# Masking the fourth score bank on VectorE in the last nine attention tiles

### What does this kernel compute?

```python
x = x + attn(layernorm(x), Wq, Wv, q_norm_w, v_norm_w)
x = x + ffn(layernorm(x), Wg, W1, W2, W3, Ws1, Ws2, Ws3)

def attn(X, ...):                      # H = 16, d = 16
    K = X.reshape(B, L, H, d)
    Q = rms_norm_multihead((X @ Wq.T).reshape(B, L, H, d), q_norm_w)
    V = rms_norm_multihead((X @ Wv.T).reshape(B, L, H, d), v_norm_w)
    W = jnp.cumsum(jnp.einsum('blhd,blhe->blhde', K, V), axis=1)
    return jnp.einsum('blhd,blhde->blhe', Q, W).reshape(B, L, D)
```

### Which lines change?

In the tiles 23 to 31 VectorE masks the bank with index 1 as it does the other three, between its masks of the banks 3 and 2. ScalarE's copy and GpSimd's mask are left out for these tiles, and the counts that TensorE waits for follow.

```diff
--- before.py
+++ after.py
@@ -93,11 +93,13 @@
     NG = T // TG
     assert D == 256 and d == 16 and F == 128 and FS == 256 and E == 32
 
+    LONE = NT - 9
+
     def banks_copied(t):
-        return t
+        return min(t, LONE)
 
     def banks_masked(t):
-        return 3 * t
+        return 3 * t + max(t - LONE, 0)
 
     def mixed(j):
         return j >= NU
@@ -480,7 +482,7 @@
                     scatter(a, 0)
                 if (a := tile_of(9)) is not None:
                     scatter(a, 1)
-                if (a := tile_of(2)) is not None:
+                if (a := tile_of(2)) is not None and a.t < LONE:
                     pool_wait(S["s_copied"], banks_copied(a.t) + 1)
                     v = s_sb[:, 1].rearrange("p g r l -> p (g r) l")
                     pool.affine_select(out=v, in_=v, compare_op=ALU.is_ge, fill=0.0, base=0,
@@ -550,7 +552,7 @@
                     wait(act, S["prob_done"], a.p - 1)
                     act.activation(ex[:, a.pb, 1, :], lg[:, a.pb, 1, :], ACT.Exp, bias=nmx[:, a.pb, 1:2], scale=1.0,
                                    accum_out=se[:, a.pb, 1:2]).then_inc(S["exp_done"], 1)
-                if (a := tile_of(3)) is not None:
+                if (a := tile_of(3)) is not None and a.t < LONE:
                     copy_scores(a, 1)
                 if (a := tile_of(2)) is not None:
                     wait(act, S["qT_ps"], a.t + 1)
@@ -1110,6 +1112,8 @@
                 if (a := tile_of(4)) is not None:
                     wait(dve, S["x2_done"], a.t + 1)
                     dve.bn_stats(st2[:], xall[:, a.t, :]).then_inc(S["stats2"], 1)
+                if (a := tile_of(3)) is not None and a.t >= LONE:
+                    mask_scores(a, 1)
                 if (a := tile_of(3)) is not None:
                     mask_scores(a, 2)
                 if (a := tile_of(4)) is not None:
```

### What did one profiled run look like?

How to read it: one execution, slowest core, us unless ns; L and a number is a source line. 1 busy time by engine, 2 the same in 40 slices (tenths; PEclk the granted TensorE clock), 3 DMA queues, 4 the chain that set the end, 5 groups by cost and what they waited for, 6 DMA issues and landing times.

```text
span 677.4 us, 17659 instructions
## 1 busy us (share of the span) xinstructions
PE 595.0 (88%) x4793; PEld 399.5 (59%) x4793; DVE 365.9 (54%) x1353; ACT 372.0 (55%) x1258; POOL 332.6 (49%) x367
## 2 busy tenths in 40 slices
PE   6999888888888899865489999999999999978997
PEld 3556555555555555522267877788878877543554
DVE  7789666676666775623342323233333333762687
ACT  3788665666665666422005665666566655542443
POOL 5102544555445554537403655565555555334993
PEclk9999887887888887877789999999999999987999
DMA  8993343334334333339225766666656655434998
GB/s 259 305 306 149 128 163 141 141 124 150 131 142 171 141 133 122 110 105 338 87 59 153 212 201 192 199 173 189 178 173 180 179 173 157 134 100 166 411 408 295
DMA packets 65084, 123.25 MB, mean 182 GB/s; under 512 B 9824, under 2 KB 44000, under 8 KB 64992
## 3 DMA queue, kind: packets, MB, share of 16 engines
q1 hardware_dynamic: 47824, 78.07, 37.0%
q0 software_dynamic: 13056, 39.86, 15.9%
q10 hardware_dynamic: 4112, 4.19, 1.8%
HBM read 58.49 MB, written 63.60 MB: 180 GB/s over the span
## 4 chain that ended last, share of the span: by engine, by line
PE 78%; issue 7%; DVE 6%; another core or an unknown queue 3%; ACT 2%; SPq 2%; ACTq 1%; DMA 1%; POOL 0%; DVEq 0%; POOLq 0%
PE pS L965 16%; PE pQV L830 10%; PE pS L981 8%; PE pS L797 7%; PE pS L743 7%; PE pO L890 6%; PE pQV L947 2%; PE pO L871 2%; PE pT L947 2%; PE pO L805 2%; PE pQV L759 2%; PE pT L776 2%; PE pO L759 2%; PE pT L819 2%
## 5 line engine op out<-in xcount | busy, mean ns | idle before, releaser
L499 POOL DMA_INDIRECT ys<-gsh,dst x144 | 138.5, 962 | 147.9 <-ACT gsh L666 104.4
L471 POOL DMA_INDIRECT xs<-xg,posi x128 | 124.3, 971 | 91.7 <-DVE xg L1213 60.4
L965 PE MATMUL pS<-w,after_a 128*128 x512 | 133.6, 383 | 2.9 <-ACT after_a L649 2.2
L965 PEld LDWEIGHTS pS<-w,after_a 128*128 128x128 f32 x512 | 87.2, 190 | 12.7 <-issue 5.2
L981 PE MATMUL pS<-w,after_a 128*128 x256 | 77.0, 383 | 0.0
L830 PE MATMUL pQV<-w 128*128 128x512 f32 x128 | 71.5, 687 | 0.5 <-ACT w L537 0.5
L1077 DVE TENSOR_TENSOR w<-pS,tri 128x512 f32<-128x512 f32 x96 | 65.0, 679 | 8.0 <-PE pS L797 7.8
L665 ACT CAST dst<-xg 128x1 int32 x128 | 24.6, 193 | 78.7 <-PE pS L981 44.6
L797 PE MATMUL pS<-w 32*128 32x256 f32 x512 | 52.7, 464 | 11.1 <-issue 10.8
L666 ACT ACTIVATE gsh<-pS,xg 128x256 f32<-128x256 f32 x128 | 60.8, 475 | 0.2 <-issue 0.2
L486 POOL TENSOR_SCALAR_AFFINE_SELECT w<-w 128x512 f32<-128x512 f32 x32 | 20.5, 640 | 82.3 <-ACT w L531 82.1
(11 more groups left out here) (222 smaller groups left out, 1131.4 us busy)
## 6 DMA issues: line engine op xcount, KB each, us to landing
xg<-xs SPq DMA_DIRECT2D x128, 160.0 KB
ys<-gsh SPq DMA_DIRECT2D x32, 512.0 KB
w<-ys SPq DMA_DIRECT2D x32, 512.0 KB, 15.2
w<-in_L_ffn_W ACTq DMA_DIRECT2D x1, 4096.0 KB
out<-xall SPq DMA_DIRECT2D x14, 256.0 KB, 6.3
xs<-padrow SPq DMA_DIRECT2D x32, 80.0 KB
xg<-xs SPq DMA_DIRECT2D x32, 80.0 KB
ys<-gsh,dst POOLq DMA_INDIRECT x144
```

The lines of the kernel that those rows point to most:

```text
L471: pool.indirect_dma_start(out=xs, out_offset=bass.IndirectOffsetOnAxis(ap=posi[:, a.r8, k:k + 1], axis=0), in_=xr[:, a.r8, :], in_offset=N ...
L499: pool.indirect_dma_start(out=ys, out_offset=bass.IndirectOffsetOnAxis(ap=dst[:, j % 8:j % 8 + 1], axis=0), in_=y[:, j % 8, :], in_offset= ...
L965: last = pe.matmul(pS[a.b][:, 0:2 * F], xgT[:, a.b, k, :], w13_of(e, k), start=(k == 0), stop=(k == KC - 1))
```

### What were the times without the change?

| | |
|---|---|
| time, median of 3 runs | 674.62 us (672.07 to 674.93) |
| the profiled execution, time | 679.12 us |
| the profiled execution, span | 677.4 us |
| mean granted TensorE clock | 0.934 |
| TensorE matmul busy | 595.0 us (88%) |
| VectorE busy | 365.9 us (54%) |
| ScalarE busy | 372.0 us (55%) |
| GpSimd busy | 332.6 us (49%) |

### Faster or slower?

Slower: a run takes 2.3% more time than it did.

The changed kernel took 692.31 us (median of 10 runs, 687.05 to 700.73) against 675.72 us (10 runs, 672.07 to 678.93). The ratio is 1.0228, with a 95% interval of 1.0192 to 1.0265: slower, clear of the noise, by some 15.4 us (0.0228 x 675.72); whether by more than 2% the interval leaves open. The ratio leaves out the execution of 700.73 us, which fell in a slower state of the chip.

What follows compares the result with a forecast made beforehand. The prediction took TensorE to bound the attention stage, with stops while GpSimd scatters. It summed 674.6 + 3.4 (later restarts) + 1.0 (VectorE's further mask) = 679.0 us, range 667 to 687.

Steps and rivals of the forecast that it cites:

- That the other engines stop while GpSimd scatters, and that the lost pauses would lengthen these stops: Attention stage: TensorE, ScalarE and VectorE stop together during GpSimd's scatters; without the masks GpSimd no longer pauses inside a pair.
- the sign: Whole kernel: slower was given a chance of 0.42, same 0.24, faster 0.34.
- That the stop moves with the end of the run, 1.7 us in each of four pairs, and half of that, 3.4 us in all: Attention stage: restart follows the scatter run's end, 1.7 us later net; four pairs cost 6.9 us, half taken, 3.4 us.
- the 7.25 us stop of ScalarE at the end of the stage: End of attention stage: last scatter issues at 291.54, ScalarE restarts at 293.83 after 7.25 us, read as the pattern repeating.
- That VectorE's further mask delays TensorE by 0.2 us in five tiles, 1.0 us: Odd-numbered attention tiles: VectorE's masks would end at 249.53, TensorE uses them from 249.33; 0.2 us in five tiles, 1.0 us.
- GpSimd's mask for nothing that TensorE waits for directly: Nine attention tiles: the removed mask, 0.64 us on GpSimd, was said not to be TensorE's direct wait.
- That instruction supply is what is held up: Attention stage: the engines' stops were read as instruction supply held up while scatters run; no size of its own.
- the restart that the prediction read: Tile 27: ScalarE, idle for 3.10 us, restarts at 255.24, 1.1 us behind the sixth scatter.
- The way to the other side, scatters done early and shorter stops: Attention stage: early scatters and shorter ScalarE and GpSimd queues save 1.1 us in each of four pairs, about 670 us; faster 0.34.

### Why the prediction missed the size

The change made the kernel 2.28% slower, some 15.4 us (medians of 675.72 and 692.31 us; 679.0 was forecast, with a range of 667 to 687). The main cause is GpSimd's order of work, not the masks. Its mask had a place between the scatters and made it wait for the next tile's scores; without it the eight scatters of a pair of tiles run without a pause, and while they do, TensorE gets its instructions off in dribs (14 matmuls in 4.7 us) and its signals reach VectorE and ScalarE late (8.4 us after the matmuls instead of 1.4). With the two pauses put back into GpSimd, and VectorE's nine masks kept, the ratio to before was 0.997 (0.9942 to 0.9998). With the masks left on the engines that had them and only GpSimd's order changed, so that the eight scatters are one run, it was 1.0242 (1.0175 to 1.0308).

The steps, one by one:

- **That the other engines stop while GpSimd scatters, and that the lost pauses would lengthen these stops.** Right, and it decided the sign. In the run of 9.8 us (7.9 us before, with a mask in it) VectorE stood 7.08 us and ScalarE 8.61 us.
- **That the stop moves with the end of the run, 1.7 us in each of four pairs, and half of that, 3.4 us in all, since the engines trickle on.** This step failed. The interval between VectorE's additions for two successive tiles, in the step where the stop falls, went from 10.78 to 15.02 us (247.00 to 257.78 before; 256.01 to 271.03 after); over the four pairs it grew by 17.9 us, of which the four steps between gave back 2.7 us. The sum, 15.2 us, is close to the measured loss of 15.4 us. The 1.7 us counted only the later end. The stop also began earlier. Before, with a mask of 0.64 us between the second and the third scatter, the signal of TensorE's state products reached VectorE 1.4 us after these matmuls (249.28 to 250.69); without it, 8.4 us after them (258.35 to 266.70). With GpSimd's waits put back but not that pause, VectorE stood 4.4 us at that place, with the pause and no wait 0.9 to 1.65 us. And TensorE came out of the long run with its products barely done: the next tile's scores began only 1.6 us after the restart (266.70 to 268.29), where before four of the sixteen had been started during the stop. TensorE's clock was a further term, put at nothing: over the four pairs it stood at its lower level for 34 us instead of 17 us, which by an estimate from these pairs made 3.5 to 7 of the 15.2 us. There was no reason in the rows to halve the term; the 7.25 us stop of ScalarE at the end of the stage, behind six scatters in a row, was a direct sample of the new case, and was read only for its end.
- **That VectorE's further mask delays TensorE by 0.2 us in five tiles, 1.0 us.** The gap is there (the masks end at 258.53, TensorE goes on at 258.64 after 0.29 us idle), but the kernel with VectorE's masks and GpSimd's pauses was not slower (0.997), so that it cost nothing that can be seen; what ScalarE no longer copies may balance it. The prediction also took GpSimd's mask for nothing that TensorE waits for directly; the program has TensorE wait for it, and before, it ended at 249.18 us, later than VectorE's last mask (248.93 us).
- **That instruction supply is what is held up.** Not shown, and for VectorE and ScalarE unlikely: both restart within 0.06 us of each other, at an instruction that waits for the same signal of TensorE, so that they probably had their instructions and lacked the signal. The kernel before shows the same at the restart that the prediction read: ScalarE at 255.24 us and VectorE at 255.30 us, both at an instruction that waits for the products with the masks. For TensorE the profile says "issue" only. What in a GpSimd scatter slows TensorE was not tried and stays open; the moved bytes alone are not it, since TensorE was busy throughout from 274 to 275 us at a DMA share of 1.01 without a scatter, and slow at 0.34 with scatters.
- **The way to the other side, scatters done early and shorter stops.** The scatters were done early (GpSimd then waited 11.8 us for VectorE), but nothing waited for them at that point, so that it brought nothing.

The Trainium skill, on the page "SBUF — State Buffer", section "SBUF: two separate sides", says that within the engine side only the port pair shared by VectorE and GpSimd causes contention, and that TensorE and ScalarE never wait on anyone there. The stops of this case are thus no matter of those ports, or the rule does not hold for them: TensorE itself lost 21.3 us in gaps of at most 1.1 us on one line. The Trainium skill, on the page "DMA: Bandwidth & Descriptors", section "Terms", says that a software-generated DMA has its descriptors written by a program on GpSimd's cores; the trace agrees to the extent that it lists a software queue (q0, software_dynamic), and that a scatter keeps GpSimd busy for 0.96 us at DMA shares from 0.22 to 0.92.

### What carries over to other kernels?

An instruction on a lightly used engine can be worth its pause: before work is taken off GpSimd, look at what stands on either side of it, and whether the scatters around it then form a run. If a trace shows engines that stop together ("remote", "issue") while indirect DMAs are issued, space these out, for instance by a wait on a later event of the main chain, and size the effect on the longest such run that the trace already holds, by the time it cost the chain and not by the shift of its end. With hindsight, here that stop was 7.25 us against 3.10 us in a pair with pauses: 4.2 us in each of four pairs, 16.6 us, where the four steps grew by 17.9 us. Here masks on VectorE with the pauses kept were as fast as before (0.997), so that the two decisions are apart.

### What did the runs show of the hardware that was not expected?

While GpSimd issued indirect DMAs at intervals of 1.26 us, TensorE started 14 matmuls in 4.7 us, and two engines restarted on a signal of its some 8 us after the matmuls that give it; 32 products like these took 1.06 us otherwise. Pauses of 0.8 us in two places brought back some 60% of the loss (ratio 1.0092 instead of 1.0228); with a wait for the next tile's scores at the second of them, all of it came back (0.997). Behind such a stretch TensorE's granted clock stood at its lower level for 6.8 to 10.2 us in each pair of tiles, against 3.4 to 6.8 us before. In the experts' stage GpSimd issues scatters as well, 31 in 50 us (500 to 550 us before), which is 1.6 us apart on average and each behind a wait for its block; TensorE was busy in all of these 50 us.
